# A chain of four graph layers on one core: sorted edges without padding, in steps of 512 places and a bucket

## The chip, the cores and the metric

The kernel runs on one core of a Trainium2 chip. The metric is the device time of one execution in microseconds (us). TensorE multiplies 128x128 weights with moving columns into PSUM, VectorE, ScalarE and GpSimd compute on SBUF (128 partitions) and PSUM, SyncE starts DMAs. GpSimd starts the indirect DMAs: one such instruction moves 128 rows whose addresses stand in an SBUF column.

## The reference

There are 12500 nodes with 64 features, 200000 edges sorted by `dst`, and four layers, each followed by a residual and a layer norm. Layers 0 and 1 sum over the edges of each `dst`. Layers 2 and 3 (in the kernel node_sums 0 and 1) sum over the edges of each **`src`**, by which the list is not sorted:

```python
def _L2_gnn_ref(x, edge_index, edge_attr, weight, bias):     # edge_attr: edge_weight
    row, col = (edge_index[0], edge_index[1])                # src, dst
    alpha = edge_attr[:, None] * (jnp.concatenate([x[row], x[col]], axis=-1) @ weight)
    sums = jax.ops.segment_sum(alpha, row, num_segments=num_node)
    counts = jax.ops.segment_sum(jnp.ones(...), row, num_segments=num_node)
    return sums / jnp.maximum(counts, 1.0)[:, None] + bias

def _L3_gnn_ref(node_features, edge_vals, W, b, edge_row, edge_col):   # src, dst
    gathered = node_features[edge_col] * edge_vals[:, None]
    return jax.ops.segment_sum(gathered, edge_row, num_segments=N_NODES) @ W + b
```

## The kernel before

Nodes lie in 98 tiles of 128 (`NT`). The edges, in `dst` order, are cut into 1664 columns of 128 (`STEPS`), four columns make a batch (416 batches, `NB`), eight batches a round of the loop in `rounds` (L93).

Five stages follow one another, each with its own program on each engine, tied by semaphores; the next begins when all engines are done. `prepare` builds the columns. `pass_gin` (L389) gathers `x[src]` for layer 0 by GpSimd (`gather_rows`, L355), one indirect DMA per column. On the side its VectorE counts how many edges of each partition have their `src` in which of 98 **buckets** (128 nodes each), its `columns()` (L457) builds columns of bucket, `src` and `dst` row, and its SyncE clears a table in DRAM, `scattered`, with 17 fills (L423). `Starts` (L508, in `node_gin`) turns the counts into the first place of each bucket: a bucket's edges are **padded to whole tiles of 128 places**, so that each tile of sorted places has one bucket. The list `sorted_tile` names the bucket of each tile. `pass_pna` is layer 1.

`pass_scatter` (L1299) sorts by `src`. VectorE takes for each edge the next place of its bucket out of a counter (L1408, L1410), maps a place to a row of the table (four dependent instructions per 16 columns, L1436 to L1441: the lane is the place modulo 128, the row lane * `TABLE` + tile). A row holds the weighted features of `dst`, the weight, a one, the `dst` row and `src` modulo 128. GpSimd writes each column of 128 rows with one indirect DMA (L1359).

`pass_sum` (L1450) reads the table back, eight tiles in a DMA of 272 KB. A batch of four tiles is one step: compares of an iota row with the `src` column make a one-hot 128x128 matrix for each tile, two on VectorE (L1538), two on GpSimd (L1492); TensorE multiplies each with its 66 columns into its own strip of PSUM (L1505); VectorE adds each of the four strips to the sums of that tile's bucket (L1545). Matrices and PSUM are double-buffered, so step q starts when step q-2 is done. The four addresses come out of registers; `round_tiles` (L370) loads all 32 of a round at once, at its head (L375). ScalarE keeps weight, `dst` and `src` of every place for the last pass (L1517 to L1519).

`pass_gather` (L1550), the last pass, does the same for layer 3: GpSimd gathers the new `x[dst]` for every sorted tile (1664 indirect DMAs into a ring of eight batches), VectorE copies the row numbers for them (L1593), makes four one-hot matrices that hold the weight instead of one (L1598), TensorE multiplies (L1578), VectorE loads four registers and adds four strips (L1603, L1609). `node_sums` (L1614) finishes either layer.

Of the kernel before, what the change touches and what calls it, by code (L numbers as in the profile page):

```python
# [28 lines left out]
C = 64  # L29
# [23 lines left out]
TABLE = STEPS + -(-(STEPS * P - E) // P)  # L53
# [6 lines left out]
FILLS = 17  # L60
ZERO = TABLE * SENT // (4 * FILLS)
assert ZERO * 4 * FILLS == TABLE * SENT
# [30 lines left out]
def rounds(eng, tick, behind, between=None):  # L93

    ahead = -(-behind // ROUND) if behind > ROUND else 1
    for b in range(ahead * ROUND):
        tick(b // ROUND * ROUND, b % ROUND)
    if between is not None:
        between()
    with eng.Fori(ahead, ROUNDS) as r:  # L100
        base = r * ROUND
        for b in range(ROUND):
            tick(base, b)
    for b in range(behind):
        tick(NB, b)


def live(base, b, lag):

    return not isinstance(base, int) or 0 <= base + b - lag < NB  # L110
# [38 lines left out]
def prepare(nc, s, A):  # L149
# [31 lines left out]
    with nc.Block() as block:  # L181
# [66 lines left out]
        def _(dve):  # L248
# [10 lines left out]
            v.memset(s.zeros, 0.0)  # L259
# [110 lines left out]
def round_tiles(eng, regs, list_row, base, b, lag, top, width):  # L370


    if b == 0:
        if not isinstance(base, int):
            eng.load(regs, list_row[0:1, bass.ds((base - lag) * B4, ROUND * B4)])  # L375
        elif base == 0:
            eng.load(regs[lag * B4:], list_row[0:1, 0:(ROUND - lag) * B4])
        else:
            eng.load(regs[0:lag * B4], list_row[0:1, (base - lag) * B4:base * B4])
    if live(base, b, lag):  # L380
        return [eng.snap(eng.snap(j, min_val=0, max_val=top) * width) for j in regs[b * B4:(b + 1) * B4]]


# [5 lines left out]
def pass_gin(nc, s, A):  # L389
# [13 lines left out]
    bucket_col, src_rel_col, dst_row_col = (ar.f32(STEPS) for _ in range(3))  # L403
# [3 lines left out]
    tiles_spread, column_work, columns_ready, saved, cleared, counted = (  # L407
        s.sem("gin_" + n) for n in ("tiles_spread", "column_work", "columns_ready", "saved", "cleared", "counted"))
# [4 lines left out]
    with nc.Block() as block:  # L413
# [6 lines left out]
        def _(sp):  # L420
            sp.dma_start(tile_i, s.tile_list.partition_broadcast(P)).then_inc(tiles_spread, 16)
            rows_of = s.scattered.rearrange("(p t) f -> p (t f)", p=P)
# [5 lines left out]
            for n, t in enumerate((s.weight_col, bucket_col, src_rel_col, dst_row_col)):  # L428
                sp.dma_start(s.saved_cols[:, n * STEPS:(n + 1) * STEPS], t).then_inc(saved, 16)
            sp.wait_ge(cleared, 16 * FILLS)  # L430
# [18 lines left out]
        def _(dve):  # L449
# [7 lines left out]
            def columns():  # L457

                v.tensor_scalar(low_i, s.feature_row, P - 1, None, ALU.bitwise_and)
                done(v.tensor_scalar(high_i, s.feature_row, 7, None, ALU.logical_shift_right))  # L460
                v.tensor_copy(src_rel_col, low_i)
                v.tensor_copy(high, high_i)
                done(v.tensor_scalar(inside, s.rel_col[:, :], 0.0, None, ALU.is_ge))
                v.scalar_tensor_tensor(out=s.message_row[:, :], in0=src_rel_col, scalar=float(NTP), in1=high,
# [8 lines left out]
                v.scalar_tensor_tensor(out=dst_row_col, in0=s.rel_col[:, :], scalar=float(NTP), in1=tile_f,  # L473
                                       op0=ALU.mult, op1=ALU.add).then_inc(columns_ready, 1)
# [33 lines left out]
class Starts:  # L508

    def __init__(self, s, wk, total, before):
        self.s = s
        self.total, self.before = total[:, 0:BUCKETS], before[:, 0:BUCKETS]
        self.ones, self.lower, self.compare = wk.f32(P), wk.f32(P), wk.f32(NT)
        self.total_i, self.ones_row = wk.i32(NT), wk.f32(NT)
        self.tiles, self.upto = wk.f32(NT), wk.f32(NT)
        self.of_tile, self.of_tile_i = wk.f32(CH), wk.i32(CH)
        self.work, self.matrices_ready, self.totals_ready, self.list_ready, self.list_stored = (
            s.sem("starts_" + n) for n in ("work", "matrices_ready", "totals_ready", "list_ready", "list_stored"))  # L520
# [11 lines left out]
    def places(self, dve, v):  # L532
        done = chain(dve, self.work)
        counter = self.s.counter
        dve.wait_ge(self.totals_ready, 1)
        done(v.tensor_scalar(self.total_i, self.total[:, 0:NT], float(P - 1), None, ALU.add))
        done(v.tensor_scalar(self.total_i, self.total_i, 7, None, ALU.logical_shift_right))
        done(v.tensor_copy(self.tiles, self.total_i))
        done(v.tensor_tensor_scan(self.upto, self.ones_row, self.tiles, 0.0, ALU.mult, ALU.add))
        done(v.tensor_tensor(self.tiles, self.upto, self.tiles, ALU.subtract))  # L540
        for c in range(CH):
            done(v.tensor_scalar(self.compare, self.upto, self.s.tile_no[:, c:c + 1], 0.0, ALU.is_le, ALU.add,
                                     accum_out=self.of_tile[:, c:c + 1]))
        v.tensor_copy(self.of_tile_i, self.of_tile).then_inc(self.list_ready, 1)
# [1262 lines left out]
```

## Time and profile before

| | us |
|---|---|
| median of 3 runs (lowest, highest) | 10744.25 (10734.9, 10751.86) |
| the profiled execution | 10763.78 |
| its span | 10762.0 |

| engine | busy us | share of the span | instructions |
|---|---|---|---|
| TensorE, matmuls (PE) | 5954.8 | 55% | 28786 |
| TensorE, weight loads (PEld) | 5101.5 | 47% | 28787 |
| VectorE (DVE) | 5766.7 | 54% | 19865 |
| ScalarE (ACT) | 1470.5 | 14% | 5251 |
| GpSimd (POOL) | 6979.1 | 65% | 7510 |

A name such as L1505 is a line of the kernel. Matmuls of fp32 appear as two instructions each, so four matmuls are eight. "DVE work L1538 [7.79 <-issue]" means that the engine was idle 7.79 us before this instruction and that no other engine's signal ended the wait. A letter q behind an engine (DVEq) is its sequencer, which runs register loads, address arithmetic and semaphores and counts as not busy.

### The profile page before, as it was taken

What the parts mean: (1) busy time and instruction counts of PE and PEld (TensorE: products, weight loads), DVE (VectorE), ACT (ScalarE), POOL (GpSimd) and SP (SyncE); (2) the same over time, 40 slices, a digit from 0 to 9 for tenths busy, and PEclk for the clock granted to TensorE, in tenths of its full rate; (3) what the DMA queues carried; (4) which work ended last, traced back from release to release, by engine and by line L of the source; (5) the groups of instructions that cost most, each with busy time, mean ns of one, the idle gap of its engine ahead of it and who ended that gap; (6) DMA issues with size and microseconds to landing.
All of it is one profiled execution on the core that took longest, in us unless ns stands there. A gap on an engine that the chain in (4) does not pass through costs nothing. (4 is left out here: it accounts for less than half of the span.)

```text
span 10762.0 us, 152824 instructions
## 1 busy us (share of the span) xinstructions
PE 5954.8 (55%) x28786; PEld 5101.5 (47%) x28787; DVE 5766.7 (54%) x19865; ACT 1470.5 (14%) x5251; POOL 6979.1 (65%) x7510
## 2 busy tenths in 40 slices
PE   2333333366999999986333333336666533333335
PEld 2333333345777777776333333336666433333334
DVE  5444444424777777777655555544444444444442
ACT  0000000012444444443000000000000000000001
POOL 4777777732777777741777777764444377777772
PEclk5555555556999999997555555555555555555555
DMA  4111121201222222211111111111111011111113
GB/s 133 53 58 60 57 62 52 65 14 42 53 53 53 53 53 53 53 43 31 53 53 53 53 53 53 53 48 50 50 50 50 23 27 27 27 27 27 27 27 21
DMA packets 432423, 508.46 MB, mean 47 GB/s; under 512 B 155819, under 2 KB 283612, under 8 KB 431736
## 3 DMA queue, kind: packets, MB, share of 16 engines
q0 software_dynamic: 214864, 230.46, 10.0%
q1 hardware_dynamic: 214293, 274.28, 8.8%
q10 hardware_dynamic: 3218, 3.20, 0.1%
q8 instruction: 17, 0.28, 0.0%
q14 instruction: 31, 0.25, 0.0%
HBM read 359.50 MB, written 147.90 MB: 47 GB/s over the span
## 5 line engine op out<-in xcount | busy, mean ns | idle before, releaser
L1359 POOL DMA_INDIRECT scattered<-work x1664 | 1626.2, 977 | 841.3 <-issue 505.7
L363 POOL DMA_INDIRECT work<-message_table,work x1664 | 1603.7, 964 | 823.8 <-issue 505.9
L363 POOL DMA_INDIRECT work<-in_x_dram,work x1664 | 1641.4, 986 | 553.8 <-issue 409.9
L363 POOL DMA_INDIRECT work<-x_saved,work x1664 | 1572.6, 945 | 656.8 <-issue 398.9
L443 PE MATMUL psum<-work 128*128 128x65 f32 x3328 | 813.6, 424 | 1347.6 <-DMA work<-in_x_dram,work 1294.6
L1578 PE MATMUL psum<-work 128*128 128x64 f32 x3328 | 817.5, 428 | 1330.7 <-DVE work L1598 706.2
L1388 PE MATMUL psum<-X,work 128*128 x3328 | 817.5, 425 | 1325.3 <-DVE work L1426 1275.6
L443 PEld LDWEIGHTS psum<-work 128*128 128x128 f32 x3328 | 740.3, 328 | 1421.0 <-issue 1293.7
L1578 PEld LDWEIGHTS psum<-work 128*128 128x128 f32 x3328 | 741.6, 328 | 1406.7 <-issue 1362.4
L1388 PEld LDWEIGHTS psum<-X,work 128*128 128x128 f32 x3328 | 741.5, 328 | 1401.4 <-issue 1401.4
L500 DVE TENSOR_TENSOR arena<-psum,arena 128x65 f32 x1664 | 375.3, 226 | 1225.1 <-PE psum L443 1034.2
L1505 PE MATMUL psum<-work 128*128 128x66 f32 x3328 | 766.4, 425 | 452.4 <-DVE arena L1545 381.5
L1609 DVE TENSOR_TENSOR arena<-psum,arena 128x64 f32 x1664 | 373.6, 225 | 1152.3 <-PE psum L1578 971.2
L1505 PEld LDWEIGHTS psum<-work 128*128 128x128 f32 x3328 | 726.5, 329 | 492.3 <-DVE arena L1545 428.6
L1492 POOL TENSOR_SCALAR work<-iota_row,work 128x128 f32<-128x128 f32 x832 | 521.3, 636 | 648.6 <-PE psum L1505 637.1
L990 DVE TENSOR_TENSOR arena<-psum,arena 128x256 f32 x1664 | 689.6, 414 | 230.6 <-issue 227.0
L903 PE MATMUL psum<-work 128*128 128x256 f32 x3328 | 793.8, 382 | 2.0 <-ACT work L946 2.0
L903 PEld LDWEIGHTS psum<-work 128*128 128x128 f32 x3328 | 601.9, 191 | 76.1 <-issue 7.5
L1408 DVE SCALAR_TENSOR_TENSOR work<-work,counter 128x99 f32<-128x99 bf16 x1664 | 529.8, 318 | 157.7 <-DVE arena L1441 53.3
L946 ACT ACTIVATE work<-psum,last_col 128x128 f32<-128x128 f32 x1664 | 474.4, 368 | 475.8 <-PE psum L911 475.7
L1426 DVE TENSOR_TENSOR work<-psum,work 128x260 f32<-128x260 f32 x416 | 178.1, 428 | 664.8 <-ACT work L1374 664.8
L1015 DVE TENSOR_TENSOR_SCAN work<-work,psum 128x512 f32<-128x512 bf16 x416 | 529.1, 1272 | 0.1
(256 smaller groups left out, 9201.1 us busy)
## 6 DMA issues: line engine op xcount, KB each, us to landing
scattered<-work SPq DMA_DIRECT2D x17, 3532.0 KB
work<-scattered SPq DMA_DIRECT2D x208, 272.0 KB, 2.7
work<-reset_rows SPq DMA_DIRECT2D x416, 128.0 KB, 2.9
work<-rel_rows SPq DMA_DIRECT2D x416, 128.0 KB, 3.1
work<-in_x_dram,work POOLq DMA_INDIRECT x1664, 2.4
work<-message_table,work POOLq DMA_INDIRECT x1664, 2.4
scattered<-work POOLq DMA_INDIRECT x1664, 2.2
work<-x_saved,work POOLq DMA_INDIRECT x1664, 2.4
```

The lines of the kernel that those rows point to most:

```text
L363: pool.indirect_dma_start(ring_rows(b % RING, i), None, table, bass.IndirectOffsetOnAxis(ap=slots[:, b, i:i + 1], axis=0)).then_inc(landed ...
L443: m = nc.tensor.matmul(o[:, i * C1:(i + 1) * C1], onehot[:, b % 2, i, :], ring[:, b % RING, i, :], start=True, stop=True)
L903: m = nc.tensor.matmul(s.bank(PART + b % 2 * 2, 2)[:, i * W4:(i + 1) * W4], onehot[:, (b - 4) % 4, i, :], parts[:, (b - 4) % 4, i, C:5 * C ...
L946: m = nc.scalar.activation(parts[:, (b - 3) % 4, i, 3 * C:5 * C], s.bank(BACK)[:, i * P:(i + 1) * P], ACT.Copy, scale=s.last_col[:, bass.d ...
L990: v.tensor_tensor(to, s.bank(PART + b % 2 * 2, 2)[:, i * W4:(i + 1) * W4], to, ALU.add).then_inc(added, 1)
L1015: v.tensor_tensor_scan(running[:, r2 % 2, :], resets[:, r2 % 4, :], s.bank(TURN), running[:, (r2 + 1) % 2, B4 * P - 1:B4 * P], ALU.add, AL ...
L1359: pool.indirect_dma_start(s.scattered, bass.IndirectOffsetOnAxis(ap=at, axis=0), rows[:, b, i, :], None).then_inc(sent[b], 16)
L1388: m = nc.tensor.matmul(s.bank(X_BANK + b % 2)[:, i * C1:(i + 1) * C1], spread[:, b % 2, i, :], s.X[:, bass.ds(tiles[i], C1)], start=True, ...
L1408: v.scalar_tensor_tensor(out=found, in0=bucket_row, scalar=at, in1=counter, op0=ALU.is_equal, op1=ALU.mult, accum_out=place[:, b * B4 + i: ...
L1492: m = nc.gpsimd.tensor_scalar(onehot[:, b % 2, i], s.iota_row[:, :], ring[:, b // 2, b % 2 * B4 + i, TAG + 1:SENT], None, ALU.is_equal)
L1505: m = nc.tensor.matmul(s.bank(PART + b % 2)[:, i * F:(i + 1) * F], onehot[:, b % 2, i, :], ring[:, b // 2, b % 2 * B4 + i, 0:F], start=Tru ...
L1578: m = nc.tensor.matmul(s.bank(PART + b % 2)[:, i * C:(i + 1) * C], onehot[:, b % 2, i, :], ring[:, b % RING, i, 0:C], start=True, stop=True)
```

## The change

Places are no longer padded: edges lie in 200000 consecutive places, and the row of the table is the place itself. 512 consecutive places are a **group** (`GROUPS_E` = 391). A step is a **pair** of a group and a bucket that has edges in it; with 98 buckets there are `PAIRS` = 391 + 97 = 488. Three lists (computed by `Starts.places`, stored in DRAM, loaded at the head of `pass_scatter`) give for each step its group and its bucket, and for each group its last step. `src` is kept whole instead of modulo 128; an edge of another bucket matches no column of the iota row.

`pass_sum`: a step is one DMA of 512 places (four to a partition), one compare of 128x512 on VectorE, four matmuls that accumulate into one strip, one add. Each engine loads one register per step where it needs an address. GpSimd computes nothing. `pass_gather`: 391 groups of four gathers; ScalarE copies the row numbers and multiplies the gathered rows by the weight; SyncE frees a ring slot when the last step of its group is done; VectorE makes four one-hot matrices and one add per step; TensorE takes its group's ring slot from a register. The fills, the mapping's lane and tile, and `round_tiles` go. `columns()` in `pass_gin` builds whole `src` numbers and sets `dst` rows of empty edges to zero.

```diff
+BATCH = B4 * P
+GROUPS_E = -(-E // BATCH)
+PAIRS = GROUPS_E + NT - 1
...
@@ pass_gin, SyncE
-            for k in range(FILLS):
-                sp.wait_ge(part_ready, (k + 1) * (NB // (FILLS + 2)))
-                sp.dma_start(rows_of[:, 4 * k * ZERO:4 * (k + 1) * ZERO].rearrange("p (n m) -> p n m", m=ZERO),
-                             s.zeros.unsqueeze(1).broadcast_to((P, 4, ZERO))).then_inc(cleared, 16)
@@ pass_gin, columns()
+                v.tensor_scalar(src_col, s.feature_row, OUTSIDE, None, ALU.add)
...
+                v.scalar_tensor_tensor(out=src_col, in0=inside, scalar=-float(OUTSIDE), in1=src_col,
+                                       op0=ALU.mult, op1=ALU.add)
...
+                v.tensor_tensor(dst_row_col, dst_row_col, inside, ALU.mult).then_inc(columns_ready, 1)
@@ pass_scatter, VectorE
-                    v.tensor_copy(place_i, place[:, half]).then_inc(map_work, HALF)
...
+                    v.tensor_copy(place_col[:, bass.ds(base * B4 + half.start, HALF * B4)], place[:, half]).then_inc(mapped, HALF)
@@ pass_sum
+    places = s.scattered.rearrange("(g p t) f -> p g (t f)", p=P, t=B4)
         def _(sp):
+                sp.load([at], s.pair_tile[0:1, bass.ds(q, 1)])
+                sp.reg_alu(group, at, 2, ALU.logical_shift_right)
+                of = sp.snap(group, min_val=0, max_val=GROUPS_E - 1)
+                wait(sp, part_ready, q - ROUND + 1)
+                wait(sp, kept, q - ROUND + 1)
+                sp.dma_start(ring[:, b].rearrange("p t f -> p (t f)"),
+                             places[:, bass.ds(of, 1), :].rearrange("p g n -> p (g n)")).then_inc(landed[b], 16)
         def _(pe):
                 for i in range(B4):
-                    m = nc.tensor.matmul(s.bank(PART + b % 2)[:, i * F:(i + 1) * F], onehot[:, b % 2, i, :],
-                                         ring[:, b // 2, b % 2 * B4 + i, 0:F], start=True, stop=True)
+                    m = nc.tensor.matmul(s.bank(PART + b % 2)[:, 0:F], onehot[:, b % 2, i, :], ring[:, b, i, 0:F],
+                                         start=i == 0, stop=i == B4 - 1)
         def _(dve):
+                if live(base, b, 2, PAIRS):
+                    dve.load([at], s.pair_offset[0:1, bass.ds(base + (b - 2), 1)])
+                    to = sums[:, bass.ds(dve.snap(at, min_val=0, max_val=NT * F), F)]
+                if live(base, b, 0, PAIRS):
                     wait(dve, part_ready, base + (b - 1))
+                    dve.wait_ge(landed[b], loads(base))
+                    v.scalar_tensor_tensor(out=onehot[:, b % 2], in0=ring[:, b, :, TAG + 1:SENT].broadcast_to((P, B4, P)),
+                                           scalar=s.pair_first[:, bass.ds(q, 1)],
+                                           in1=s.iota_row[:, :].unsqueeze(1).broadcast_to((P, B4, P)),
+                                           op0=ALU.subtract, op1=ALU.is_equal).then_inc(onehot_ready, 1)
+                if live(base, b, 2, PAIRS):
+                    dve.wait_ge(part_ready, base + (b - 1))
+                    dve.wait_ge(added, base + (b - 1))
+                    v.tensor_tensor(to, s.bank(PART + b % 2)[:, 0:F], to, ALU.add).then_inc(added, 1)
@@ pass_gather
         def _(pool):
+                pool.wait_ge(slots_ready, base + (b + 1))
+                wait(pool, freed, base + (b - RING + 1))
         def _(sp):
+                sp.load([last], s.pair_last[0:1, bass.ds(base + b, 1)])
+                sp.reg_alu(steps, last, 1, ALU.max)
+                sp.wait_ge(part_ready, sp.snap(steps, min_val=1, max_val=PAIRS))
+                sp.sem_inc(freed, 1)
         def _(act):
+                    nc.scalar.copy(slots[:, b, :], s.sorted_dst[:, steps4(base, b)]).then_inc(slots_ready, 1)
...
+                    act.wait_ge(landed[r], arrival(base, r) if b >= LAG else arrival(base - ROUND, r))
+                    for i in range(B4):
+                        at = bass.ds((base + (b - LAG)) * B4 + i, 1)
+                        m = nc.scalar.activation(ring[:, r, i, 0:C], ring[:, r, i, 0:C], ACT.Copy, scale=s.sorted_weight[:, at])
         def _(dve):
                     for i in range(B4):
+                        m = v.tensor_scalar(onehot[:, b % 2, i], s.iota_row[:, :], s.pair_first[:, bass.ds(q, 1)],
+                                            s.sorted_src[:, bass.ds(n + i, 1)], ALU.add, ALU.is_equal)
```

## Rows read from the trace of the kernel before

**Rows 1.** Stretches: first pass, scatter, summing, last; columns PE, PEld, DVE, ACT, POOL, clock, DMA, GB/s

```profile
135.00:2300.00 2165.00, 814.05 (x3330) 740.73 (x3331) 916.53 (x2721) 0.00 (x0) 1641.38 (x1664) 0.50 0.19 56
...
5032.00:7193.00 2161.00, 817.53 (x3328) 741.51 (x3328) 1265.27 (x6243) 165.12 (x1248) 1626.21 (x1664) 0.50 0.19 52
7193.00:8361.00 1168.00, 766.41 (x3328) 726.55 (x3328) 540.71 (x2497) 86.22 (x624) 521.31 (x832) 0.50 0.17 50
...
8498.00:10614.00 2116.00, 817.52 (x3328) 741.57 (x3328) 899.81 (x3745) 0.00 (x0) 1572.63 (x1664) 0.50 0.17 26
```

**Rows 2.** Timeline of the summing pass: start us, us, engine, instruction, [idle before, what ended it]

```profile
7200.93 3.28 PEld L1505 LDWEIGHTS psum<-work 128*128 128x128 f32 x15 [62.86 <-DVE work L1538]
...
7781.06 0.29 DVE L1538 TENSOR_SCALAR work<-iota_row,work 128x128 f32<-128x128 f32 x1 [7.79 <-issue]
...
7782.78 14.91 PE L1505 MATMUL psum<-work 128*128 128x66 f32 x64 [7.48 <-DVE arena L1545]
...
7786.51 3.49 PEld L1505 LDWEIGHTS psum<-work 128*128 128x128 f32 x16 [0.25 <-DVE arena L1545]
```

**Rows 3.** Source view, register loads: ns min/median/max, first and last start

```profile
L375 DVEq TENSOR_LOAD <-arena x51: 7106/7109/7130, 7213.8 to 8333.0; - x51
...
L1603 DVEq TENSOR_LOAD <-arena x416: 944/948/962, 8504.2 to 10604.4; - x139
```

**Rows 4.** Source view of the gathers of the last pass

```profile
L363 POOL DMA_INDIRECT work<-x_saved,work x1664: 940/944/1063, 8504.8 to 10583.3; - x185
```

**Rows 5.** Timeline, first and last moments of the last pass

```profile
8498.56 5.39 DVE L1586 MEMSET arena<- 128x6400 f32 x1 [5.96 <-issue]
...
10609.66 1.33 DVE L1609 TENSOR_TENSOR arena<-psum,arena 128x64 f32 x4 [5.07 <-PE psum L1578]
```

**Rows 6.** Source view of L363 from 10560 us on: its transfers' landing

```profile
DMA to landing us min/median/max: 16.5/20.2/24.0
```

**Rows 7.** Instructions by line on VectorE: busy us, mean ns, idle before

```profile
L1410 DVE SCALAR_TENSOR_TENSOR counter<-work,counter 128x99 f32<-128x99 bf16 x1664 | 528.0, 317 | 0.1
...
L1545 DVE TENSOR_TENSOR arena<-psum,arena 128x66 f32 x1664 | 377.1, 227 | 124.6 <-PE psum L1505 2.5 <-issue 0.3 <-DVE arena L1545 0.2
...
L671 DVE SCALAR_TENSOR_TENSOR work<-X,one_eps,arena 128x260 f32 (+1 forms) x25 | 12.1, 486 | 6.1 <-PE psum L631 4.7 <-DVE counter L547 0.4
```

**Rows 8.** Timeline of the last pass, one step: gather, matmuls, first add

```profile
9500.93 0.95 POOL L363 DMA_INDIRECT work<-x_saved,work  x1 [0.30 <-issue]
9501.08 1.96 PE L1578 MATMUL psum<-work 128*128 128x64 f32 x8 [1.89 <-DMA work<-x_saved,work]
...
9503.28 0.23 DVE L1609 TENSOR_TENSOR arena<-psum,arena 128x64 f32 x1 [1.03 <-PE psum L1578]
```

**Rows 9.** DMA issues: KB each, median us from issue to landing

```profile
work<-scattered SPq DMA_DIRECT2D x208, 272.0 KB, 2.7
...
work<-rel_rows SPq DMA_DIRECT2D x416, 128.0 KB, 3.1
...
work<-x_saved,work POOLq DMA_INDIRECT x1664, 2.4
```

**Rows 10.** Instructions by line: gathers of first and last pass, ScalarE of the second

```profile
L363 POOL DMA_INDIRECT work<-in_x_dram,work x1664 | 1641.4, 986 | 553.8 <-issue 409.9 <-DVE work L480 112.8 <-DVE arena L500 30.8
...
L363 POOL DMA_INDIRECT work<-x_saved,work x1664 | 1572.6, 945 | 656.8 <-issue 398.9 <-DVE work L1593 176.2 <-DVE arena L1609 81.7
...
L946 ACT ACTIVATE work<-psum,last_col 128x128 f32<-128x128 f32 x1664 | 474.4, 368 | 475.8 <-PE psum L911 475.7
```

**Rows 11.** Source view of the scatters

```profile
L1359 POOL DMA_INDIRECT scattered<-work x1664: 965/969/1355, 5051.9 to 7184.0; - x185
```

**Rows 12.** Instructions by line from 141 to 170 us, start of the first pass

```profile
L363 POOL DMA_INDIRECT work<-in_x_dram,work x18 | 23.6, 1310 | 52.1 <-DVE work L480 47.0 <-issue 4.9 <-DVE arena L500 0.3
```

**Rows 13.** Stretches: node stage behind the summing pass, middle of the second edge pass

```profile
8370.00:8460.00 90.00, 90.00 (x323) 67.20 (x322) 24.71 (x65) 12.88 (x23) 0.00 (x0) 0.50 0.00 0
4000.00:4600.00 600.00, 584.42 (x3547) 458.10 (x3546) 475.32 (x1066) 276.97 (x827) 455.85 (x474) 1.00 0.24 53
```

More of the change, by code:

```diff
@@ L90, in i32, with rounds @@
         return self.f32(n).bitcast(I32)
-def rounds(eng, tick, behind, between=None):
+def rounds(eng, tick, behind, between=None, total=NB):
     ahead = -(-behind // ROUND) if behind > ROUND else 1
+    whole = total // ROUND
     for b in range(ahead * ROUND):
@@ L99, in rounds @@
         between()
-    with eng.Fori(ahead, ROUNDS) as r:
+    with eng.Fori(ahead, whole) as r:
         base = r * ROUND
@@ L103, in rounds, with live @@
             tick(base, b)
[L104 to L110, printed above, removed]
+    for b in range(total - whole * ROUND + behind):
+        tick((whole + b // ROUND) * ROUND, b % ROUND)
+def live(base, b, lag, total=NB):
+    return not isinstance(base, int) or 0 <= base + b - lag < total
 def wait(eng, sem, value):
@@ L540, in places @@
[L540 to L544, printed above, removed]
-        v.scalar_tensor_tensor(out=counter[:, 0:NT], in0=self.tiles, scalar=float(P), in1=self.before[:, 0:NT],
-                               op0=ALU.mult, op1=ALU.add)
@@ L547, in places @@
[L547 to L553 removed]
+        done(v.tensor_copy(self.counts, self.total[:, 0:NT]))
+        done(v.tensor_tensor_scan(self.upto, self.ones_row, self.counts, 0.0, ALU.mult, ALU.add))
@@ new lines, in places @@
+        for c in range(n):
+            done(v.tensor_scalar(self.compare, self.step, self.s.tile_no[:, c:c + 1], 0.0, ALU.is_lt, ALU.add,
+                                     accum_out=self.bucket[:, c:c + 1]))
+        for c in range(n):
+            done(v.tensor_scalar(self.compare, self.group, self.s.tile_no[:, c:c + 1], 0.0, ALU.is_le, ALU.add,
+                                     accum_out=self.ended[:, c:c + 1]))
+        v.tensor_tensor(counter[:, 0:NT], self.counts, self.before[:, 0:NT], ALU.add)
@@ new lines, in places @@
+        done(v.tensor_tensor(self.first, numbers, self.bucket, ALU.subtract))
+        v.tensor_tensor(self.ended, numbers, self.ended, ALU.add)
+        v.tensor_scalar(self.lists_i[:, 0, :], self.first, float(B4), None, ALU.mult)
+        done(v.tensor_copy(self.lists_i[:, 1, :], self.bucket))
+        done(v.tensor_scalar(self.lists_i[:, 2, :], self.ended, 1.0, None, ALU.add))
+        v.engine_nop().then_inc(self.lists_ready, 1)
+    def store(self, nc, sp):
+        sp.wait_ge(self.lists_ready, 1)
+        with nc.allow_non_contiguous_dma(reason="one number for each step"):
+            for k in range(3):
+                sp.dma_start(self.s.pair_lists[k].rearrange("(c p) -> p c", p=P), self.lists_i[:, k, :]).then_inc(self.lists_stored, 16)
+        sp.wait_ge(self.lists_stored, 16 * 3)
@@ L1546, in _ @@
[L1546 to L1571 removed]
+            v.memset(sums, 0.0).then_inc(added, 1)
@@ L1572, in tick @@
+            tile, offset = dve.alloc_register("last_tile"), dve.alloc_register("last_offset")
             def tick(base, b):
                 q = base + b
[L1574 to L1579 removed]
@@ L1614, in node_sums @@
+            rounds(dve, tick, 2, total=PAIRS)
+            dve.wait_ge(added, PAIRS + 1)
 def node_sums(nc, s, A, layer, out=None):
```

340 lines of the change are left out of this document (153 added, 187 removed).

## The prediction

> **What bounds the kernel now.** I read the long passes as stretches first, then inside each the timeline of the engine that works longest, then single instructions. The profiled execution took 10763.8 us (its span is 10762.0), 19.5 above the median of the runs (10744.25). I make the sum against the profiled execution and take the 19.5 off at the end.
>
> The change touches three passes and a preparation inside a fourth: the first edge pass (2165 us), the scatter (2161), the summing pass (1168) and the last pass (2116) [rows 1]. In all but the summing pass GpSimd is the busiest engine. In the summing pass it is TensorE, yet TensorE is busy only 766 of 1168 us, so a third of that pass is not arithmetic.
>
> The timeline of the summing pass shows where that third goes. TensorE runs the 64 matmul instructions of a round of 8 steps in 14.9 us and has sat idle 7.5 before them, while VectorE's first compare of the round comes after 7.8 us of "issue", a wait for nothing that another engine does [rows 2]. The cause is on VectorE's own sequencer: the load of 32 tile numbers into registers at the head of each round, 7109 ns, 51 times [rows 3]. 52 rounds by 14.9 + 7.5 = 22.4 give 1165, the whole pass.
>
> The last pass is bound by GpSimd: 1664 gathers start between 8504.8 and 10583.3, one every 1.250 us (2078.5/1663) [rows 4]. Its last gathers land 16.5 to 24 us after issue [rows 6], where the median of the pass is 2.4 [rows 9]. Those steps are padding: all 128 rows come from one address.
>
> **Summing pass.** There are 391 groups of 512 sorted places, and each of the 97 inner bucket limits adds one step: 488 steps instead of 416. A step now holds four matmuls that accumulate into one 66-column strip, one compare of 128x512, one add of 128x66 and a load of a single register. What goes: three of four adds, GpSimd's share of the compares, and the 32-register load.
>
> TensorE: the work per step is the same eight instructions. Two steps without a gap take 3.49 us, so 1.745 a step; with the gap of 0.25 that follows each pair ("DVE arena L1545", the fourth add) it is 1.87 [rows 2]. After the change that add is gone from the chain, so I take 1.76, between the two ends and near the lower one.
>
> Can VectorE keep up? The compare with two inputs and a scalar is not in the trace at this size. The same form takes 317 ns at 99 elements and 486 at 260, so 1.05 ns an element, and by that line 0.75 us at 512; the add takes 0.227 [rows 7]. VectorE sees the end of a matmul group 0.24 us after it (PE 9501.08 + 1.96 = 9503.04, add at 9503.28) [rows 8]. From the end of step q-2, the compare of step q and the add of q-2 are therefore done after 0.24 + 0.75 + 0.23 = 1.22 us. Step q may start without a gap up to 2 x 1.745 - 1.96 = 1.53 us after that same end. 0.3 us is to spare, so TensorE is the bound.
>
> The one-register load stands at the head of a tick, ahead of the wait for step q-2. 32 registers take 7109 ns and 4 take 948, so 220 for each more and about 0.29 for one [rows 3]. The floor and ceiling I give it are 0.22 and 0.95. It runs while TensorE works on q-2, so I cost it at nothing: its cover is that matmul time. SyncE and ScalarE take such a load per step too, beside one DMA issue and three copies of four columns; no row shows these together, so I take them as hidden under the 1.76 and keep the third rival for the case that they are not.
>
> Ends: the first weight load comes 7.9 us after the stage begins, behind the clearing of the sums [rows 2]; the longer compare makes that 8.3, and 0.6 stays behind the last step. So 8.9 + 488 x 1.76 = 868 us against 1168: **-300** (-308 at 1.745, -247 at 1.87).
>
> **Last pass.** GpSimd issues 391 x 4 = 1564 gathers, 100 fewer: 100 x 1.250 = -125. Its first gather waits today for VectorE's clearing of the sums (8498.56 + 5.39; first gather 8504.8) [rows 4, 5]; afterwards ScalarE copies the row numbers with nothing ahead of them: -5.4. The tail: from the start of the last gather (10583.3) to the end of the last add (10609.66 + 1.33) are 27.7 us [rows 4, 5]. Without a run of padding it is 1.0 for the gather, 2.4 to land, four ScalarE scalings of 128x64 (under 4 x 0.37 by the 128x128 row [rows 10]; I take 1.0), 1.96 of matmul, 0.24 and 0.23: 6.8. The last group still has 192 empty places, so I allow 2 more: -19. Together **-149**.
>
> What could take GpSimd's rate away: it waits on a count that SyncE raises when TensorE has finished a group eight back, so 40 us are there for some 7 us of scaling, matmuls and semaphores. TensorE has 1955/488 = 4.0 us for each step and needs 1.96; VectorE is busy 900 us for 416 steps of four compares and four adds today [rows 1], 2.2 a step, and three adds go. All are covered. If a gather took the 969 ns of a scatter instead of 945 [rows 10, 11], 1564 x 0.024 = +38 would be the worst.
>
> **First pass.** Seventeen fills of 3532 KB go. GpSimd's idle time there ends on its own issue and on VectorE, never on a transfer, so I take 0; the lower bound is the 41 ns by which a gather is longer there than in the last pass (986 against 945 [rows 10]), 1664 x 0.041 = -68, were it all theirs. Three more passes over 1664 columns are added on VectorE, while eight batches are already queued for GpSimd. Eighteen gathers beside the thirteen old ones took 1310 ns on average [rows 12], 18 x 0.366 = 6.6 us too long, so I take +2, between 0 and 5.
>
> **Scatter, preparation, node stages.** VectorE's four mapping instructions become one. GpSimd issues the same 1664 scatters from 5051.9 to 7184.0, 1.282 us each, of which 0.969 are its work [rows 11] and 0.30 the same gap that stands between gathers [rows 8]: nothing of VectorE is on that path, so 0 (at most -14, if each came down to 0.969 + 0.305). The rest I take as nothing.
>
> **Sum.** -300 - 149 + 2 + 0 = -447. 10763.8 - 447 = 10316.8, less 19.5: **10297 us**.
>
> **Rivals.**
> *The clock rises.* TensorE's granted clock is 0.50, 1.2 GHz of its two levels, through the whole summing pass, also through its 14.9 us without a gap; the second edge pass runs at 1.00 [rows 1, 13]. If unbroken work lifted it to 2.4 GHz, a step's matmuls would take 0.87 us and VectorE would bound at 0.75 + 0.23 = 0.98 to 1.1: 8.9 + 488 x 1.0 = 497, another -371, so 9926 us. Against it: the node stage behind this pass keeps TensorE 90.00 of 90.00 us busy at 0.50 with the same kind of narrow matmuls [rows 13]. The Trainium skill, "TensorE: Matmul & The Clock Gate", section "Part 1: The HAM clock gate", says that the engine begins throttled and that sustained matmul activity releases it; by that rule the gap-free pass would come out as in this rival. This trace does not bear it out for such matmuls: 90 busy us at 0.50. Chance 5%.
>
> *The register load is not hidden.* If it waited until VectorE's queue is empty and cost the 0.95 of a four-register load, a step would be 0.75 + 0.23 + 0.95 = 1.93: 8.9 + 942 = 951, only -217, so 10380 us. For it: the 7.8 us idle show that a load can stop this engine. Against it: in the last pass a load of 948 ns stands in each of the 416 steps [rows 3], and the pass keeps GpSimd's pace. Chance 5%.
>
> *Slower: the loads of the summing pass become the bound.* SyncE fetches 136 KB for each step, 488 x, where 272 KB came 208 times, and now from one contiguous block. Today's loads land in 2.7 us and a 128 KB broadcast in 3.1 [rows 9]. Eight may be in flight, so they should hide. If they did not overlap and cost 3.1 each, the pass would take 8.9 + 1513 = 1522, +354; with -147 elsewhere +207, so 10951 us. From 2.68 us per load on the gain of the whole change is gone ((1168 + 147 - 8.9)/488 = 2.68). Today two loads of 136 KB arrive per 3.74 us in the bursts, so this decides itself far off. Chance 4%, other slower ends included.
>
> **How the numbers follow.** The forecast holds 86%, the rivals 5, 5 and 4. Its own range is 10240 to 10375: below, 1.745 a step, the -14 of the scatter and part of the -68; above, 1.87 a step and part of the +38. To hold 8 in 10 against what I have not seen I reach to 10430, which takes in the second rival; the first and third stay out. A measurement of this kernel tells about 0.2% (21 us) from no change. Faster holds the forecast and the first two rivals, 0.95; within 0.2% would need two errors that cancel, 0.01; slower 0.04.
>
> **What would show it.** Summing pass: near 870 us, TensorE busy over 95%, clock 0.50, no idle of 7 us on VectorE, the weight loads waiting for nothing; a gap in front of them that ends on VectorE's compare would make my VectorE chain wrong, one that ends on the load of places the third rival right. Last pass: 1564 gathers at 1.25 us, first one within 2 us of the stage's start, 8 to 9 us between the last gather and the last add. First pass and scatter: within 10 us of before; if the first pass is 60 us shorter, the fills did cost. The prediction is wrong if the summing pass is above 930 or below 840, or if GpSimd waits for SyncE's count.

## The result, and the profile after

The changed kernel takes 10257.6 us (median of 4 runs, 10246.73 to 10260.03) against 10748.06 for the kernel before beside it: ratio 0.9541, interval 0.9526 to 0.9556. Measured again, unedited (e0_same), it took 10296.55 against 10770.65: 0.9558, 0.9543 to 0.9572. The forecast was 10297 of 10744.25, a ratio of 0.9584.

The four stretches of [rows 1] after the change; the columns are the same.

```profile
135.00:2255.00 2120.00, 817.12 (x3328) 740.88 (x3328) 920.25 (x2719) 0.00 (x0) 1597.82 (x1664) 0.50 0.14 28
5000.00:7163.00 2163.00, 817.15 (x3328) 740.79 (x3328) 1232.53 (x5921) 165.34 (x1248) 1631.04 (x1664) 0.50 0.20 52
7163.00:8004.00 841.00, 833.12 (x3904) 832.92 (x3904) 439.19 (x977) 194.73 (x1464) 0.00 (x0) 0.50 0.29 81
8140.00:10112.00 1972.00, 935.89 (x3904) 862.58 (x3904) 657.97 (x2442) 449.48 (x1957) 1485.73 (x1564) 0.50 0.16 26
```

In the summing pass TensorE is busy 833.12 of 841 us, 1.707 for each of the 488 steps, where it was 766 of 1168; the clock has stayed at 0.50. Inside it (timeline, answering [rows 2]):

```profile
7164.03 5.56 DVE L1512 MEMSET arena<- 128x6600 f32 x1 [47.53 <-issue]
...
7170.19 10.08 PE L1489 MATMUL psum<-work 128*128 128x66 f32 x46 [62.47 <-DVE work L1523]
...
7497.72 6.18 PE L1489 MATMUL psum<-work 128*128 128x66 f32 x28
...
7498.95 0.22 DVE L1530 TENSOR_TENSOR arena<-psum,arena 128x66 f32 x1
...
7499.99 0.75 DVE L1523 SCALAR_TENSOR_TENSOR work<-work,arena,iota_row 128x512 f32<-128x512 f32 x1 [0.82 <-PE psum L1489]
```

TensorE has no gap; VectorE does 0.75 and 0.22 a step and then waits 0.82 for TensorE. The register loads (source view, answering [rows 3]; first and last start at the end):

```profile
L1518 DVEq TENSOR_LOAD <-arena x488: 299/305/331, 7166.5 to 8001.8; - x163
...
L1599 PEldq TENSOR_LOAD <-arena x488: 297/301/338, 8140.4 to 10101.9; - x163
```

One register is 0.305 us (0.29 was predicted). The last pass (source view of its gathers, answering [rows 4]) and its two ends (timeline, answering [rows 5]):

```profile
L1564 POOL DMA_INDIRECT work<-x_saved,work x1564: 940/944/6895, 8141.4 to 10102.5; - x196
```

```profile
8140.37 0.76 ACT L1583 COPY work<-arena 128x4 int32<-128x4 int32 x7 [12.55 <-PEq L1743]
8141.40 6.89 POOL L1564 DMA_INDIRECT work<-x_saved,work  x1 [987.15 <-ACT work L1583]
8141.81 5.56 DVE L1616 MEMSET arena<- 128x6600 f32 x1 [6.01 <-issue]
...
8148.60 0.97 POOL L1564 DMA_INDIRECT work<-x_saved,work  x1 [0.30 <-issue]
...
10102.51 0.94 POOL L1564 DMA_INDIRECT work<-x_saved,work  x1 [0.30 <-issue]
...
10108.74 0.23 DVE L1634 TENSOR_TENSOR arena<-psum,arena 128x64 f32 x1 [5.01 <-PE psum L1608]
```

The first gather starts early, as predicted, but lasts 6.89 us beside the clearing. The tail is 6.5 us (10102.51 to 10108.97).

The account, each profile against the profile of before (span 10762.0). Passes go from their first own instruction to their last, register loads included; the first pass goes to its last gather's start, the scatter from its first scatter's start to its last:

| us | predicted | first profile | e0_same |
|---|---|---|---|
| first pass | +2 | -43.9 | +1.2 |
| layer 1 and node stages up to the scatter | 0 | +8.3 | +2.4 |
| scatter | 0 | +4.9 | +2.2 |
| summing pass | -300 | -325.7 | -325.7 |
| last pass | -149 | -148.1 | -143.8 |
| rest | 0 | -0.7 | -0.6 |
| sum | -447 | -505.2 | -464.3 |

So two things ask for a cause: 26 us in the summing pass, which come back in every profile, and 44 us in the first pass, which do not. The 8.3 and 4.9 us of the next two lines, 2.4 and 2.2 in the second profile, stay without one.

### The profile page after: what moved, and what is told of

It is laid out like the page before. It is cut to its first block and busy times, and to the rows that moved or that the text cites. A ratio compares the mean times of both kernels' runs of the same rounds, so it can differ in the third digit from the quotient of the medians.

```text
span 10256.8 us, 163020 instructions
## 1 busy us (share of the span) xinstructions
PE 6150.3 (60%) x29938; PEld 5333.6 (52%) x29939; DVE 5395.1 (53%) x16729; ACT 2031.0 (20%) x8047; POOL 6332.7 (62%) x6578
## 5 line engine op out<-in xcount | busy, mean ns | idle before, releaser
L1564 POOL DMA_INDIRECT work<-x_saved,work x1564 | 1485.7, 950 | 1463.5 <-ACT work L1583 987.1
L364 POOL DMA_INDIRECT work<-in_x_dram,work x1664 | 1597.8, 960 | 553.5 <-issue 399.2
L1608 PE MATMUL psum<-work 128*128 x3904 | 935.9, 426 | 1068.2 <-ACT work L1589 1059.8
L424 PEld LDWEIGHTS psum<-work 128*128 128x128 f32 x3328 | 740.9, 328 | 1377.6 <-issue 1354.0
L1608 PEld LDWEIGHTS psum<-work 128*128 128x128 f32 x3904 | 862.6, 328 | 1141.6 <-issue 1141.6
L1626 DVE TENSOR_SCALAR work<-iota_row,arena 128x128 f32<-128x128 f32 x1952 | 552.6, 363 | 1297.3 <-PE psum L1608 1297.2
L1489 PE MATMUL psum<-work 128*128 128x66 f32 x3904 | 833.1, 421 | 62.5 <-DVE work L1523 62.5
L1489 PEld LDWEIGHTS psum<-work 128*128 128x128 f32 x3904 | 832.9, 333 | 62.7 <-DVE work L1523 62.7
L1589 ACT ACTIVATE work<-work,arena 128x64 f32<-128x64 f32 x1564 | 416.0, 337 | 1517.1 <-DMA work<-x_saved,work 1517.1
L905 PEld LDWEIGHTS psum<-work 128*128 128x128 f32 x3328 | 600.8, 190 | 77.0 <-issue 7.4
L1523 DVE SCALAR_TENSOR_TENSOR work<-work,arena,iota_row 128x512 f32<-128x512 f32 x488 | 366.7, 752 | 398.2 <-PE psum L1489 398.2
```

The source lines that it names most:

```text
L364: pool.indirect_dma_start(ring_rows(b % RING, i), None, table, bass.IndirectOffsetOnAxis(ap=slots[:, b, i:i + 1], axis=0)).then_inc(landed ...
L424: m = nc.tensor.matmul(o[:, i * C1:(i + 1) * C1], onehot[:, b % 2, i, :], ring[:, b % RING, i, :], start=True, stop=True)
L905: m = nc.tensor.matmul(s.bank(PART + b % 2 * 2, 2)[:, i * W4:(i + 1) * W4], onehot[:, (b - 4) % 4, i, :], parts[:, (b - 4) % 4, i, C:5 * C ...
L1489: m = nc.tensor.matmul(s.bank(PART + b % 2)[:, 0:F], onehot[:, b % 2, i, :], ring[:, b, i, 0:F], start=i == 0, stop=i == B4 - 1)
L1564: pool.indirect_dma_start(ring[:, b, i, :], None, table, bass.IndirectOffsetOnAxis(ap=slots[:, b, i:i + 1], axis=0)).then_inc(landed[b], 16)
L1608: m = nc.tensor.matmul(s.bank(PART + b % 2)[:, 0:C], onehot[:, b % 2, i, :], ring_flat[:, bass.ds(of + i * C1, C)], start=i == 0, stop=i = ...
```

## Experiments

My theory was the prediction's: the register load stopped VectorE and so TensorE; after the change TensorE bounds the summing pass at clock 0.50, GpSimd the last. The runs test each part, and what stood open: the first pass and the first gather.

**e2_spread: the kernel before, its load cut in eight.**

```diff
-    tiles = round_tiles(dve, js, s.sorted_tile, base, b, 2, NT, F)          # 32 registers at b == 0
+    if live(base, b, 2):
+        dve.load(js, s.sorted_tile[0:1, steps4(base, b, 2)])                # 4 registers, each step
...
```

> The kernel before, with one thing done: VectorE loads the four tile numbers of a step at the step, instead of the 32 of a round at the round's head. Padding, four separate strips, four adds a step and GpSimd's share of the compares all stay. Theory A, the summing pass lost its third to the 7.1 us register load alone: with the load gone a step takes 1.87 us (two steps 3.49 and a gap of 0.25), 416 steps and 9 us 787 us instead of 1167.4, the kernel about 10365, so the kernel before could have had more than the summing pass of the change gives (840.8) with all its padding. Rival B, the load stays on VectorE's path at 0.95 us a step beside four adds that run one behind the other: the step is 2.1 to 2.4 us, the pass 880 to 1010, the kernel 10460 to 10590. Rival C, the load isn't what TensorE waited for: the pass stays at 1167 and the kernel at 10748.

10791.75 against 10783.4 (1.0009, 1.0 to 1.0019): nothing gained, summing pass 1173.0. By the time alone this is rival C. Timeline of one step:

```profile
7701.14 1.97 PE L1505 MATMUL psum<-work 128*128 128x66 f32 x8 [0.74 <-DVE arena L1547]
7702.26 0.29 DVE L1540 TENSOR_SCALAR work<-iota_row,work 128x128 f32<-128x128 f32 x1 [1.17 <-issue]
...
7702.84 0.96 DVE L1547 TENSOR_TENSOR arena<-psum,arena 128x66 f32 x3
...
7703.86 1.97 PE L1505 MATMUL psum<-work 128*128 128x66 f32 x8 [0.75 <-DVE arena L1547]
```

The 7.8 us that VectorE sat idle once a round have become 1.17 each step, and TensorE waits 0.75 each step for the last add. This step is 2.71 us: 1.17 of idle around the load (948 ns here) and 1.54 of compares and adds (7702.26 to 7703.80). So TensorE does wait for the chain with the load in it: rival B's mechanism, at more than its price, and rival C's time by coincidence. Theory A's size, a step of 1.87, did not come, so it stayed open whether the load or the adds one behind the other are the loss.

**e8_no_list: the kernel before without any load in that pass.** Its adds go to fixed places, so it leaves out the load and the address arithmetic behind it.

```diff
...
-    tiles = round_tiles(dve, js, s.sorted_tile, base, b, 2, NT, F)
+    tiles = [(b * B4 + i) * F for i in range(B4)]
```

> The kernel before, with the summing pass's register loads taken out: the four adds of a step go to fixed places, so the sums of that pass are not the reference's. Everything else, the padding, the four adds a step and GpSimd's half of the compares, stays. Spreading the loads over the steps left the pass at 1173 us, 2.72 us a step on VectorE (1.17 idle around a load of 0.95, and 1.54 of compares and adds). Theory A, the load is the third that the pass loses, wherever it stands, because VectorE's waits keep its sequencer from running ahead: without it VectorE needs about 1.7 us, TensorE bounds at 1.87, the pass is about 787 us and the kernel some 380 us shorter. Rival B, the four adds one behind the other and the waits between them bound, and the load only filled time that was lost anyway: the step stays above 2.3 us, the pass above 965, the gain under 200 us.

10396.57, pass 780.2. Its matmuls (stretch of the pass):

```profile
7221.00:7993.00 772.00, 767.28 (x3328) 731.60 (x3328) 501.48 (x2494) 84.67 (x612) 519.42 (x832) 0.50 0.26 74
```

TensorE's work, 767 us as before, now fits into a stretch of 772 us, 1.86 a step; before it took 1156 from the first matmul to the last (7200.9 to 8357.1). Theory A: the load, with its address arithmetic, was the whole third, with the padding and all four adds in place. It also shows that unpadding by itself gained nothing in this pass: 416 padded steps without a load take 780, the change's 488 steps 841.6.

**e7_four_registers: the changed kernel with the load of the last pass before.**

```diff
...
-    dve.load([at], s.pair_offset[0:1, bass.ds(base + (b - 2), 1)])
+    dve.load([at, *more], s.pair_offset[0:1, bass.ds(base + (b - 2), 4)])
```

> The changed kernel, with VectorE in the summing pass loading four registers a step (948 ns) instead of one (0.30); three of them are not used. Theory A, the load runs on VectorE's sequencer while TensorE multiplies and is hidden up to about a microsecond: the step stays at 1.71 us and the pass at 841. Rival B, the load waits until VectorE's queue is empty and adds up with the compare and the add: 0.75 + 0.22 + 0.95 + 0.2 = 2.1 us a step, the pass about 1040 (+200).

10296.15 (one run) beside e0_same's 10296.55; pass 852.7 against 841.6, so 1.729 a step, 0.023 more. Theory A but for those 11 us. The same 0.95 us load that e2_spread pays in full is hidden here. My reading is that only one add stands behind the wait for TensorE and that VectorE has 0.82 us to spare; no run takes the two apart.

**e5_wide: 136 moving columns instead of 66.**

```diff
-    m = nc.tensor.matmul(s.bank(PART + b % 2)[:, 0:F], onehot[:, b % 2, i, :], ring[:, b, i, 0:F],
...
+    at = b * slot + i * SENT
+    m = nc.tensor.matmul(s.bank(PART + b % 2)[:, 0:2 * SENT], onehot[:, b % 2, i, :], ring_flat[:, at:at + 2 * SENT],
...
```

> The changed kernel, with 136 columns instead of 66 in the moving operand of the summing pass's matmuls (the added columns are read by nobody). TensorE runs that pass at a granted clock of 0.50, 832.8 of 833.0 us busy, 1.706 us a step. Theory A, the clock stays at 0.50: a step grows with the columns, 8 instructions over 128 rows of stationary and 66 moving columns take 1.706, with 136 moving ones about 1.706 x (128 + 4 x 136/2)/(128 + 4 x 66/2) = 2.6 us; the pass about 1270 us (+430) and the kernel about 10690. Rival B, the clock goes to 1.00 with the wider matmuls: the step is about 1.3 us, the pass 645 to 690 and the kernel about 10100 (-160).

10061.61 against 10783.4: 0.9333 (0.9317 to 0.9348). The pass is 590.9 us. Its stretch:

```profile
7207.00:7789.00 582.00, 515.73 (x3904) 473.87 (x3904) 433.06 (x975) 192.59 (x1448) 0.00 (x0) 0.99 0.41 115
```

Twice the columns, and 251 us less: the granted clock is 0.99. Rival B, and faster than its price: the step is 1.19. TensorE is now idle 11% of the pass, so unbroken work is not what tells the two kernels apart; the width of the matmuls, with the room that it needs in the ring, is all that was edited. The Trainium skill, "TensorE: Matmul & The Clock Gate", section "Part 1: The HAM clock gate", says that sustained matmul activity releases the clock. The change's pass does not bear that out: 833 us without a gap at 0.50.

**b1_wide_deep and b2_two_queues.** Toward a better version. b1 adds to e5_wide four buffers instead of two and the edits of e3_one_input and e6_pieces (below); b2 also lets GpSimd fetch the odd steps.

```diff
-    onehot = wk.f32(2 * B4 * P) ...          # b1: also the strips and waits, the add three steps behind
+    onehot = wk.f32(4 * B4 * P) ...
...
+    if b % 2 != odd: return                  # b2: fetch(sp, 0) and fetch(pool, 1)
```

> The changed kernel with four edits together: one-input compares in the first pass, 136 columns in the summing pass's matmuls, there four one-hot tiles and four PSUM strips instead of two with the add one step later, and the last pass's clearing in 12 pieces. With wide matmuls alone the summing pass has the clock at 1.00 and a step takes 1.18 us, in which VectorE waits for TensorE and TensorE for VectorE every second step. Theory A, the two-deep buffers cost that: with four the step comes down to what TensorE needs, 1.05 to 1.10 us, the pass some 45 us shorter; with -25 in the first pass and -5 in the last the kernel is some 75 us under the one with wide matmuls alone (10061.6), so about 9985. Rival B, VectorE's compare, add and sequencer need the 1.18 themselves: no change in that pass, about 10030.

9971.53 against 10770.65 (0.9257, 0.9244 to 0.9269). The time is near theory A's, but not for its reason: the edits of the other passes gave more than they promised (beside e5_wide's profile 53 us in the first pass and 9.8 in the last, where 25 and 5 were expected), and the summing pass only went from 590.9 to 584.5. That is rival B's step of 1.18, though not for its reason either. Waits of 300 us in the middle (who, for what: total, times, longest):

```profile
ACT arena L1510 <- DMA work<-scattered: 199.2, 253, 1.1
DVE work L1530 <- DMA work<-scattered: 52.6, 137, 0.8
```

VectorE now waits for places to arrive. SyncE's sequencer spends about 1.12 us on each fetch, of which 0.266 is its register load and 0.333 the issue. Its issues in 7300 to 7600 us (source views), first e5_wide, then b1_wide_deep:

```profile
L1479 SPq DMA_DIRECT2D work<-scattered x253: 332/333/342, 7300.2 to 7599.4; - x127
...
L1481 SPq DMA_DIRECT2D work<-scattered x253: 332/333/342, 7299.8 to 7599.0; - x127
```

One issue every 1.187 us in both, with no wait on SyncE's sequencer in between; in the change's own pass it waits some 0.6 us before each. So the step of 1.19 in e5_wide was already this rate, and not the two-deep buffers that theory A blamed.

> The kernel with four edits, and in the summing pass GpSimd, idle there, fetches the odd steps' places and SyncE the even ones. With four-deep buffers a step still took 1.18 us and VectorE waited for the transfers; SyncE needed 1.12 us of its sequencer for each issue (register load 0.27, arithmetic 0.13, issue 0.33, and the gaps between) and its loop some 0.4 us per 8. Theory A, SyncE's sequencer is the bound, not the transfers, which keep the DMA engines 42% busy: with half of the issues the step is TensorE's 1.05 to 1.10 us, the pass 525 to 550 instead of 584.5 and the kernel about 9925. Rival B, the transfers themselves or the copies of ScalarE bound: the step stays at 1.18 and the kernel at 9971.5.

9917.51 against 10776.61: 0.9201 (0.9189 to 0.9214). Summing pass 527.8; its stretch:

```profile
7147.00:7666.00 519.00, 490.93 (x3904) 478.34 (x3904) 432.69 (x975) 192.26 (x1446) 128.87 (x240) 0.99 0.44 129
```

1.063 us a step at nearly the same DMA share (0.44 beside 0.42): the issuing sequencer was the bound, not the transfers. Theory A. This is my third rival in another form, at 1.18 instead of 2.68 us, seen only when TensorE runs at the higher clock. It is the fastest version.

**e1_fills, e0_same, e3_one_input, e9_fills_one_input: the first pass.** e1 puts the fills back; e3 replaces the compare with two inputs from SBUF; e9 does both.

```diff
-    v.tensor_tensor(onehot[:, b % 2], s.iota_row[:, :]..., s.rel_col[:, steps4(base, b, lag)]..., ALU.is_equal)
+    for i in range(B4):                                                     # e3, e9
+        m = v.tensor_scalar(onehot[:, b % 2, i], s.iota_row[:, :], s.rel_col[:, at], None, ALU.is_equal)
...
```

> The changed kernel, with the 17 fills of 3532 KB of the kernel before put back into its first pass (they go to a tensor that nothing reads). Theory A, the fills made the first pass longer: its 1664 gathers go back from one every 1.265 us to about 1.291, their mean from 960 ns to about 986, and the kernel from 10257.6 to about 10300 us (+44). Rival B, the 43.9 us of the first pass come from something else (the three more column passes, another place of a tile, another phase of VectorE against GpSimd by chance): the gathers stay near 960 ns and the kernel at 10258, within 10 us.

> The changed kernel once more, nothing edited, for the first pass: with the fills its gathers lasted 986 ns on average in the kernel before and 994 and 996 in two more profiles, without them 960 in the changed kernel, but 981 in the kernel with wide matmuls, whose first pass is the same. Theory A, the fills cost all of it: the mean is 960 again. Rival B, the phase of the compare against the gathers wanders from run to run and the fills only make it worse: the mean is anywhere between 945 and 985, and the first pass differs by 30 us or so between profiles of one and the same code.

> The changed kernel, with the first pass's compare of 128x512 with two inputs from SBUF written as four compares of 128x128 with one input tensor and a column as scalar, as the scatter and the last pass have them. Theory A, gathers are lengthened by the two-input compare that runs beside them (overlapped ones last 1069 ns on average, the others 0.94): the mean goes from 960 ns to 945, the first pass from 1.265 to 1.25 us per gather, and the kernel loses some 25 us (about 10232). Rival B, any VectorE work on SBUF lengthens them, or the landings do: no change, within 5 us, or longer by what four instructions cost more than one.

> The changed kernel with one-input compares in the first pass, and the 17 fills of the kernel before put back there. With one-input compares and no fills the first pass's last gather began at 2225.9 and 2226.4 us in two profiles. Theory A, the fills cost the gathers time of their own: it begins 10 us or more later and the mean gather is above 955 ns. Rival B, the fills cost nothing, and the differences of the two-input form were its phase: within 5 us of 2226, mean 949.

The gathers of the pass by line (busy us, mean ns, idle before), first the changed kernel's first profile, then e0_same, the same code:

```profile
L364 POOL DMA_INDIRECT work<-in_x_dram,work x1664 | 1597.8, 960 | 553.5 <-issue 399.2 <-DVE arena L486 85.6 <-DVE work L466 68.4
```

```profile
L364 POOL DMA_INDIRECT work<-in_x_dram,work x1664 | 1643.1, 987 | 553.4 <-issue 401.0 <-DVE work L466 115.8 <-DVE arena L486 36.0
```

One program, 45 us apart; the idle time is equal to 0.1 us. What differs is where the gathers fall beside the compare (I call it the phase). Timeline of e0_same:

```profile
1002.79 1.94 DVE L475 TENSOR_SCALAR_CACHE_REDUCE arena<-arena,iota_row 128x1664 bf16<-128x1664 bf16 x1
1004.00 0.94 POOL L364 DMA_INDIRECT work<-in_x_dram,work  x1 [0.30 <-issue]
...
1007.65 0.69 DVE L470 TENSOR_TENSOR work<-iota_row,rel_col 128x512 f32<-128x512 f32 x1
1007.74 1.42 POOL L364 DMA_INDIRECT work<-in_x_dram,work  x1 [0.30 <-DVE work L466]
```

The gather at 1007.74 starts inside a compare (L470) and ends 0.82 us after it; the one at 1004.00 starts inside another instruction (L475) and keeps its 0.94. From 172 us on, 272 gathers of e0_same start inside a compare and 103 of the first profile. They lose 64.0 and 19.1 us against 0.944 each, which is the whole difference; no other gather lasts longer than 0.962.

e1_fills has 994 and took 10314.63 (0.9566, 0.955 to 0.9582, which overlaps e0_same's interval). That is its theory A by the number, but e0_same is nearly as long without fills. The other profiles without fills have 981 (e5_wide, e7_four_registers) and 984 (e6_pieces), those with fills 986 (before), 994 (e8_no_list) and 996 (e2_spread). By these alone rival B of e0_same holds, its 987 just past the 985 that it named, and a cost of the fills stays possible. e3_one_input and e9_fills_one_input, a fence each:

```profile
L364 POOL DMA_INDIRECT work<-in_x_dram,work x1664 | 1578.9, 949 | 553.2 <-issue 398.3 <-DVE work L466 84.6 <-DVE arena L487 69.8
```

```profile
L367 POOL DMA_INDIRECT work<-in_x_dram,work x1664 | 1582.7, 951 | 553.4 <-issue 408.3 <-DVE work L475 90.8 <-DVE arena L496 53.6
```

With the four compares the spread is gone: 949 to 950 ns and a last gather at 2225.9, 2226.4 and 2227.5 us in three profiles (e3, b1, b2), 2229.7 with the fills (e9, one run). But the edit changes two things, the second SBUF input and the length of an instruction (0.69 us to 0.28), and the second input is not the condition. Two timelines beside one-input instructions, e9_fills_one_input and e3_one_input:

```profile
269.33 0.88 DVE L481 TENSOR_SCALAR work<-iota_row,rel_col 128x128 f32<-128x128 f32 x4
269.80 1.03 POOL L367 DMA_INDIRECT work<-in_x_dram,work  x1 [0.30 <-DVE work L475]
...
150.74 1.02 DVE L441 TENSOR_SCALAR arena<-work 128x1664 int32<-128x1664 int32 x1
151.16 1.65 POOL L364 DMA_INDIRECT work<-in_x_dram,work  x1 [0.30 <-issue]
```

Both gathers are lengthened. Behind the column passes one compare of 128x128 holds a gather up by 0.09 us at most, one of 128x512 by up to 0.53. With compares of one input the fills cost 2 to 4 us. Beside the long compare their cost stays open: 295 to 327 gathers start inside one in the four profiles with fills, 103 to 272 in the five without. e3_one_input took 10253.27 against 10783.4 (0.9509, 0.9493 to 0.9525); its 0.0049 under e0_same are twice the 25 us of theory A, because the first profile, from which I took the 25, has the shortest gathers of the five without fills. Why the gathers fall differently beside the compares from run to run stays open.

**e6_pieces: the last pass's clearing in 12 pieces.**

```diff
-    v.memset(sums, 0.0).then_inc(added, 1)
...
+    for k in range(PIECES):
+        m = v.memset(sums[:, k * step:(k + 1) * step], 0.0)
...
```

> The changed kernel, with the last pass's clearing of the sums cut in 12 instructions of about 0.5 us. The first gather of that pass lasted 6.9 us instead of 0.94, beside one clearing of 5.56 us. Theory A, the gather stands still until the VectorE instruction beside it has ended: the first gather lasts 0.94 to 1.6 us, and the pass is 5 us shorter. Rival B, the gather is long because it is the first of the stage, or it waits for all VectorE work that is queued: it stays near 6.9 us.

10287.38, one run. Timeline of the first gathers and of the clearing:

```profile
8170.98 6.90 DVE L1619 MEMSET arena<- 128x550 f32 x12 [4.75 <-PEq L1747]
...
8171.84 0.99 POOL L1564 DMA_INDIRECT work<-x_saved,work  x1 [987.18 <-ACT work L1583]
8173.13 0.97 POOL L1564 DMA_INDIRECT work<-x_saved,work  x1 [0.30 <-issue]
```

Theory A: beside short clearings the first gather lasts 0.99, and the second starts 2.3 us into the pass (8170.8 to 8173.13) instead of 8.3. The pass is 1967.5 us, where the seven profiles of it with one clearing have 1969.1 to 1976.7.

## Why the prediction was right, point by point

- **What bounded the summing pass** (the load of 32 registers): shown by e8_no_list, which takes 387 us off it. That it is the sequencer's place in VectorE's program, not the length of one load, e2_spread added: the same load in eight parts costs the same.
- **Summing pass, -300, was -325.7.** The mis-sized term is the step: 1.707 us, not 1.76 nor the lower end of 1.745 (488 x 0.053 = 26). 3.49 us for 16 weight loads in [rows 2] counts the whole length of the last one, which in a run without gaps lies beside the next matmul. The two rows of weight loads there had the better figure: 16 weight loads take 3.49 and 15 take 3.28, so one more takes 0.21, as 1.707/8 = 0.213 after the change.
- **VectorE keeps up**: compare 0.75 and add 0.22 as worked out. The spare of 0.3 a step is not read off directly; what the trace shows is that VectorE waits 0.82 a step for TensorE, and TensorE for nothing. The second rival is false: e7_four_registers pays 11 us for the whole 0.95, not 83 (951 less 868).
- **The clock rival** failed for the change, and its condition, "if unbroken work lifted it", was wrong: 833 us without a gap did not. Its price was near: at 0.99, with twice the columns, the pass takes 590.9 in e5_wide and 527.8 in b2_two_queues, for its 497. The node stage of [rows 13], its evidence against, is only in part of the same kind: 187 of the 323 matmuls there are 128x64, the others have 128 or 256 columns.
- **The loads rival**: false at 2.68 us; at 1.19 it appears in e5_wide and b1_wide_deep, and there it is SyncE's issuing that bounds, not the transfers.
- **Last pass, -149, was -148.1 and -143.8**, with one step wrong inside: "-5.4" at the start failed. The second gather starts 8.3 us into its pass (8140.3 to 8148.60), where it was 9.0 before (8497.2 to 8506.2), since the clearing moved from ahead of the first gather to beside it. The tail gave 21.2 (27.7 to 6.5) where 19 were named, and another 3.0 behind the last add (3.4 to the pass's end before, 0.4 after). 1564 gathers at 1.251 us are as predicted. GpSimd's waits for SyncE's count, which were to show the prediction wrong, add up to 79.5 us; they are 261 of 0.3 each, in place of the 0.30 that stood between gathers before, and cost nothing.
- **First pass, +2**: +1.2 in e0_same, which is in part luck. The term's own reason holds: up to 172 us the gathers lose 8.5 us beside the column passes, 6.6 before the change. The rest is the phase: gathers that start inside a compare lose 64.7 us in the profile of before, 64.0 in e0_same and 19.1 in the first profile, whose -43.9 this is. What the prediction named as proof that "the fills did cost" would have misled: one profile could not tell.
- The range held; the time lies 40 under the forecast in the first measurement, of which 26 are the step. The rest is not separated in the timed runs: the two ratios overlap. That e0_same's 10296.55 meets the forecast of 10297 is luck, since the kernel before took 26 us more beside it than in the prediction's runs.

## What to carry to other kernels

Ask whether the engine that loads a register has time to spare. In the kernel before VectorE had none, and the loads cost their full length however they were cut (passes of 1167 and 1173 us, 780 without them); in the changed one it waits for TensorE anyway, and 0.95 a step costs 11 us in all. When TensorE bounds a stage, read the granted clock before counting instructions: here a wider operand with useless columns took 251 us off a pass of 842. When the clock rises, look for the next bound before blaming the buffers: here it was the rate at which one sequencer issues DMAs. And when one pass moves by 40 us that no step of the change explains, profile the same code twice and count how often two engines meet.

## What the runs showed of the hardware

- A gather issued by GpSimd takes 0.94 us. If it starts inside a VectorE compare, it ends 0.82 us after that compare where that is later: 1.42 us beside a two-input one of 128x512 (0.69 us), 1.03 beside a one-input one of 128x128 (0.28 us). Inside a `TENSOR_SCALAR_CACHE_REDUCE` of 1.94 us it keeps 0.94. The Trainium skill, "SBUF — State Buffer", section "SBUF: two separate sides", says that VectorE and GpSimd share a port pair as an exclusive lock, for a VectorE operation with two SBUF inputs among others, and that whichever starts first holds it for its whole instruction. The gathers that start inside a compare agree. In the other order the trace does not: compares that start 0.2 to 0.6 us into a gather of e0_same take their 0.69 as always.
- A clearing of 128x6600 (5.56 us) that started 0.41 us into a gather lengthened it from 0.94 to 6.89 us, to 0.92 after its own end; beside twelve of 128x550 the gather took 0.99.
- 128x128 by 128x66 fp32 matmuls ran 833 us without a gap at a granted clock of 0.50; with 136 columns and 11% idle it was 0.99.
- One register loaded from SBUF took 0.266 us on SyncE and 0.305 on VectorE (medians), four 0.948, thirty-two 7.109.
- SyncE issued one DMA with its address from a register every 1.187 us, with the DMA engines 42% busy; with GpSimd issuing every second one a step took 1.063.
